# The slot weights of a mixture-of-experts stage, computed with the probabilities as TensorE weights

### What does this kernel compute?

```python
def _L0_ffn_ref(x, Wr, W1, b1, W2, b2):          # x: 8 x 256 x 128, layer-normed
    capacity = int(T / E * CAP_FACTOR)           # 40 slots for each of 8 experts
    probs = softmax(x @ Wr, axis=-1)
    topk_probs, topk_experts = top_k(probs, 2)
    ...
    pos = ...                                    # place of a token in its expert's queue
    keep = pos < capacity
    buf = buf.at[e_flat, b_idx, pos_c].add(x_rep * keep)
    h = relu(buf @ W1 + b1)
    y = h @ W2 + b2
    y_tok = y[e_flat, b_idx, pos_c] * keep * p_flat
    return y_tok.reshape(B, T, K, C).sum(axis=2)

x = x + 0.5 * _L0_ffn_ref(_layernorm(x), ...)
x = x + _L0_attn_ref(_layernorm(x), ...)         # squared scores, causal, 16 heads
x = x + 0.5 * _L0_ffn_ref(_layernorm(x), ...)
```

### What was edited?

The roles in `pw` are exchanged. The probabilities of a batch become the weights: `p16` now has four blocks of eight columns (high part, low part, two blocks of zeros), 32 columns in all. The one-hot rows of 320 slots move past them, and the four batches write to four groups of 32 rows of one bank. VectorE multiplies the bank (128 x 320) with `prow` by a broadcast, which keeps in each row the slots of that row's expert, and writes `pm` to SBUF. A new stage `pv` has TensorE sum the rows: for each slot tile, `pm` as f32 weights by the four columns of `pbatch`, one column per batch. VectorE then copies the 12 columns to `pslot`. `pv` takes a bank of its own. GpSimd builds `pgrid` and `pbatch` in place of `pmask`, and VectorE reduces `pgrid` to `prow` once, in the first `pw`.

The places of the stages in the lists: on TensorE `pw.0.0 pv.0.0`; `pw.0.1 qk.0.1.0 qk.0.1.1 pv.0.1`; `pw.1.0 dph.1.1.2 dpl.1.1.2 pv.1.0`; `pw.1.1 down.1.1.0 down.1.1.1 pv.1.1`. On VectorE `pv` follows `pw` at once in all four units; in the second unit both come after `qk.0.1.1`.

```diff
-        p16 = sb("p16", [P, GT, 2, E], f16)
+        p16 = sb("p16", [P, GT, 4, E], f16)
...
-        pmask = sb("pmask", [P, GB * KT * 2 * E])
+        pgrid = sb("pgrid", [P, P // E, E])
+        prow = sb("prow", [P, E])
+        pbatch = sb("pbatch", [P, GB])
+        pm = sb("pm", [P, SP_])
...
                 elif kind == "pw":
-                    _, l, g = s
                     if n == 0:
                         dve.wait_ge(consts_made, 2)
+                        link(dve.tensor_reduce(prow[:, :], pgrid[:, :, :].rearrange("p i e -> p e i"), AX.X, ALU.max))
                     wait_ready(dve, s)
-                    pm = yp[:, 0, 0:GB * KT * 2 * E]
-                    if before(DVE_ORDER, s, "yt"):
-                        dve.wait_ge(yl_ready, before(DVE_ORDER, s, "yt"))
-                    dve.tensor_tensor(pm, bank(s)[:, 0:GB * KT * 2 * E], pmask[:, :], ALU.mult).then_inc(taken(s), 1)
+                    dve.tensor_tensor(pm[:, 0:SLOTS].rearrange("p (e c) -> p e c", e=E),
+                                      bank(s)[:, 0:SLOTS].rearrange("p (e c) -> p e c", e=E),
+                                      prow[:, :].unsqueeze(2).broadcast_to([P, E, CAP]), ALU.mult).then_inc(taken(s), 1)
+                elif kind == "pv":
+                    wait_ready(dve, s)
+                    dve.tensor_copy(pslot[:, parity(*s[1:]), :].rearrange("p (b k) -> p b k", k=KT),
+                                    bank(s)[:, 0:KT * GB].rearrange("p (k b) -> p b k", b=GB)).then_inc(taken(s), 1)
                     wait_taken(dve, s)
-                    link(dve.tensor_reduce(pslot[:, parity(l, g), :], pm.rearrange("p (s a) -> p s a", a=2 * E), AX.X, ALU.add))
...
-                    for i in range(GB):
-                        for k in range(KT):
-                            o = (i * KT + k) * 2 * E
-                            for t in range(TT):
-                                last = mm(m[:, o:o + 2 * E], oh[:, parity(*s[1:]), TT * i + t, k * P:(k + 1) * P],
-                                          p16[:, TT * i + t, :, :], start=(t == 0), stop=(t == TT - 1))
+                    for t in range(TT):
+                        for i in range(GB):
+                            row = P // GB * i
+                            last = mm(m[row:row + P // GB, 0:SLOTS], p16[:, TT * i + t, :, :],
+                                      oh[:, parity(*s[1:]), TT * i + t, 0:SLOTS], start=(t == 0), stop=(t == TT - 1))
+                elif kind == "pv":
+                    wait_taken(pe, ("pw",) + s[1:])
+                    for k in range(KT):
+                        last = mm(m[:, k * GB:(k + 1) * GB], pm[:, k * P:(k + 1) * P], pbatch[:, :], start=True, stop=True)
```

More of the change, by code:

```diff
@@ L69 @@
              ("xe", 0), ("xe", 1), ("xe", 3), ("xe", 4), ("xe", 5)}
-MISC = ("wc", "rx", "rl", "bt", "xt", "lg", "ps", "pw", "dph", "dpl", "yt", "cb", "qk", "v", "ox", "oT", "wo")
+MISC = ("wc", "rx", "rl", "bt", "xt", "lg", "ps", "pw", "pv", "dph", "dpl", "yt", "cb", "qk", "v", "ox", "oT", "wo")
 def stages(text):
@@ L82 @@
 lg.0.1.0 xt.0.3 up.0.0.5 lg.0.1.1 down.0.0.2 down.0.0.3 down.0.0.4 ps.0.1 up.0.0.6 up.0.0.7 down.0.0.5
[L83 to L88, removed]
+dph.0.1.0 dpl.0.1.0 dph.0.1.1 dpl.0.1.1 down.0.0.6 dph.0.1.2 dpl.0.1.2 dph.0.1.3 dpl.0.1.3 pw.0.0 pv.0.0
+yt.0.0.0 down.0.0.7 up.0.1.0 yt.0.0.1 yt.0.0.2 up.0.1.1 up.0.1.2 down.0.1.0 cb.0.0.0 cb.0.0.1 cb.0.0.2
+up.0.1.3 up.0.1.4 down.0.1.1 cb.0.0.3 down.0.1.2 xt.1.0 down.0.1.3 qk.0.0.0 qk.0.0.1 pw.0.1 qk.0.1.0 qk.0.1.1
+pv.0.1 v.0 up.0.1.5 up.0.1.6 yt.0.1.0 down.0.1.4 down.0.1.5 up.0.1.7 v.1 down.0.1.6 down.0.1.7 xt.1.1 yt.0.1.1
+yt.0.1.2 qk.1.0.0 qk.1.0.1 qk.1.1.0 qk.1.1.1 sc.0.0 sc.0.1 v.2 cb.0.1.0 cb.0.1.1 sc.0.2 sc.0.3 cb.0.1.2 sc.0.4
+v.3 av.0.0 sc.0.5 sc.0.6 cb.0.1.3 sc.0.7 av.0.1 sc.1.0 sc.1.1 av.0.2 sc.1.2 xt.1.2 sc.1.3 av.0.3 sc.1.4 sc.1.5
 av.1.0 av.1.1 sc.1.6 sc.1.7 v.4 qk.2.0.0 ox.0 sc.2.0 sc.2.1 av.1.2 sc.2.2 oT.0 qk.2.0.1 qk.2.1.0 qk.2.1.1
@@ L98 @@
 up.1.0.4 down.1.0.2 xt.2.3 up.1.0.5 lg.1.1.1 down.1.0.3 down.1.0.4 up.1.0.6 down.1.0.5 ps.1.1 up.1.0.7
[L99 to L102, removed]
+down.1.0.6 dph.1.1.0 down.1.0.7 dpl.1.1.0 dph.1.1.1 dpl.1.1.1 pw.1.0 dph.1.1.2 dpl.1.1.2 pv.1.0 dph.1.1.3
+dpl.1.1.3 yt.1.0.0 yt.1.0.1 up.1.1.0 up.1.1.1 yt.1.0.2 up.1.1.2 pw.1.1 down.1.1.0 down.1.1.1 pv.1.1 up.1.1.3
+cb.1.0.0 cb.1.0.1 cb.1.0.2 cb.1.0.3 up.1.1.4 down.1.1.2 up.1.1.5 down.1.1.3 down.1.1.4 up.1.1.6 down.1.1.5
+up.1.1.7 yt.1.1.0 down.1.1.6 down.1.1.7 yt.1.1.1 yt.1.1.2 yt.1.1.3 ca.1.1 cb.1.1.0 cb.1.1.1 cb.1.1.2 cb.1.1.3
 """)
@@ L128 @@
 ln1.0.3 xt.0.2 lnx.0.3 ln2.0.3 xt.0.3 lg.0.1.0 lg.0.1.1 c1.0.1 c2.0.1 ps.0.1 dpl.0.1.0 dpl.0.1.1 sm.0.0
[L129 to L139, removed]
+dpl.0.1.2 dpl.0.1.3 pw.0.0 pv.0.0 yt.0.0.0 sm.0.1 yl.0.0.0 yt.0.0.1 yt.0.0.2 yl.0.0.1 yl.0.0.2 cb.0.0.0
+cb.0.0.1 ln1.1.0 cb.0.0.2 lnx.1.0 ln2.1.0 cb.0.0.3 xt.1.0 ln1.1.1 qk.0.0.0 qk.0.0.1 qk.0.1.0 qk.0.1.1 pw.0.1
+pv.0.1 v.0 yt.0.1.0 yl.0.1.0 lnx.1.1 ln2.1.1 xt.1.1 yt.0.1.1 yt.0.1.2 yl.0.1.1 yl.0.1.2 qk.1.0.0 qk.1.0.1
+qk.1.1.0 qk.1.1.1 cb.0.1.0 cb.0.1.1 ln1.1.2 lnx.1.2 ln2.1.2 cb.0.1.2 cb.0.1.3 ln1.1.3 xt.1.2 v.4 ox.0 qk.2.0.0
+lnx.1.3 qk.2.0.1 qk.2.1.0 qk.2.1.1 wo.0 ox.1 ln2.1.3 xe.2.0 v.5 xe.2.1 ox.2 xt.1.3 wo.1 ln1.2.0 qk.3.0.0
+qk.3.0.1 qk.3.1.0 qk.3.1.1 wo.2 ox.3 lnx.2.0 ln2.2.0 wo.3 ln1.2.1 xt.2.0 lnx.2.1 ln2.2.1 ox.4 lg.1.0.0 xt.2.1
+lg.1.0.1 c1.1.0 c2.1.0 ox.5 wo.4 xe.6.0 ps.1.0 wo.5 xe.6.1 ln1.2.2 ox.6 xe.7.0 lnx.2.2 xe.7.1 ln2.2.2 ox.7
+wo.6 xt.2.2 sm.1.0 lg.1.1.0 wo.7 ln1.2.3 lnx.2.3 ln2.2.3 xt.2.3 lg.1.1.1 c1.1.1 c2.1.1 ps.1.1 dpl.1.1.0
+dpl.1.1.1 pw.1.0 pv.1.0 dpl.1.1.2 dpl.1.1.3 yt.1.0.0 sm.1.1 yl.1.0.0 yt.1.0.1 yt.1.0.2 yl.1.0.1 yl.1.0.2
+pw.1.1 pv.1.1 cb.1.0.0 cb.1.0.1 cb.1.0.2 cb.1.0.3 yt.1.1.0 yl.1.1.0 yt.1.1.1 yt.1.1.2 yl.1.1.1 yt.1.1.3
+yl.1.1.2 yl.1.1.3 cb.1.1.0 cb.1.1.1 cb.1.1.2 cb.1.1.3
 """)
@@ L521, in _ @@
             pool.memset(oh[:, :, :, SLOTS:], 0.0)
-            pm = pmask[:, :].rearrange("p (b k a e) -> p b k a e", b=GB, k=KT, a=2)
-            link(pool.memset(pmask[:, :], 1.0))
-            link(pool.affine_select(out=pm, in_=pm, pattern=[[0, GB], [P, KT], [0, 2], [-CAP, E]],
+            pool.memset(pm[:, SLOTS:], 0.0)
+            pool.memset(p16[:, :, 2:, :], 0.0)
+            link(pool.memset(pgrid[:, :, :], 0.0))
+            pool.affine_select(out=pgrid[:, :, :], in_=pgrid[:, :, :], pattern=[[-E, P // E], [-1, E]],
+                               compare_op=ALU.not_equal, fill=1.0, base=0, channel_multiplier=1)
+            link(pool.memset(pbatch[:, :], 1.0))
+            link(pool.affine_select(out=pbatch[:, :], in_=pbatch[:, :], pattern=[[-P // GB, GB]],
                                     compare_op=ALU.is_ge, fill=0.0, base=0, channel_multiplier=1))
-            last = pool.affine_select(out=pm, in_=pm, pattern=[[0, GB], [-P, KT], [0, 2], [CAP, E]],
-                                      compare_op=ALU.is_gt, fill=0.0, base=CAP, channel_multiplier=-1)
+            last = pool.affine_select(out=pbatch[:, :], in_=pbatch[:, :], pattern=[[P // GB, GB]],
+                                      compare_op=ALU.is_gt, fill=0.0, base=P // GB, channel_multiplier=-1)
             last.then_inc(consts_made, 1)
```

### What does the profiler show before the change?

The page is one execution under the profiler, slowest core; times in us unless marked ns, Lnnn a source line. Parts: engine busy times, 40 slices in busy tenths (PEclk is TensorE's granted clock), DMA queues, the critical chain, the costliest instruction groups (busy, mean ns, idle before and its releaser), DMA issues.

```text
span 192.0 us, 5891 instructions
## 1 busy us (share of the span) xinstructions
PE 176.9 (92%) x2253; PEld 141.2 (74%) x2253; DVE 140.6 (73%) x400; ACT 149.8 (78%) x357; POOL 64.7 (34%) x102
## 2 busy tenths in 40 slices
PE   7986888899999999998999999989999999999962
PEld 7963787789988957554675565555599998999952
DVE  0799988888868688929666699799888578750262
ACT  3688698769686869998979999989978687956830
POOL 8906628000000005865475577778400000000000
PEclk9999999999999999999999999999999999999998
DMA  5999920170005499479756937624400008021003
GB/s 136 317 327 322 198 55 0 23 144 0 3 0 166 143 223 250 124 211 226 208 143 172 246 110 211 173 55 84 84 3 0 3 0 164 3 59 55 0 5 109
DMA packets 34284, 22.82 MB, mean 119 GB/s; under 512 B 14248, under 2 KB 31184, under 8 KB 34256
## 3 DMA queue, kind: packets, MB, share of 16 engines
q1 hardware_dynamic: 34112, 22.44, 46.4%
q10 hardware_dynamic: 144, 0.00, 0.0%
HBM read 14.05 MB, written 5.24 MB: 100 GB/s over the span
## 4 chain that ended last, share of the span: by engine, by line
PE 53%; DVE 18%; DMA 11%; SPq 9%; issue 3%; ACT 3%; DVEq 0%; POOL 0%; ACTq 0%; POOLq 0%
PE psB L1007 14%; DMA qk_parts<-qk 7%; SPq L472 5%; PE psB L1077 4%; PE psB L983 4%; DMA stack<-qk_parts 4%; PE psS L888 3%; PE psS L889 3%; PE psS L890 3%; DVE xn L723 3%; PE psB L898 2%; SPq L469 2%; PE psS L1060 2%; PE psB L1016 2%; PE psS L907 2%
## 5 line engine op out<-in xcount | busy, mean ns | idle before, releaser
L554 POOL TENSOR_SCALAR_AFFINE_SELECT amat<-amat 128x512 f32<-128x512 f32 x64 | 44.3, 696 | 59.7 <-ACT amat L637 58.3
L637 ACT ACTIVATE amat<-psS 128x768 f32<-128x768 f32 x64 | 49.3, 818 | 4.3 <-PE psS L1062 3.8
L608 ACT ACTIVATE hid<-psS,biasT 128x160 f32<-128x160 f32 x128 | 39.4, 399 | 10.5 <-PE psB L1007 8.3
L1007 PE MATMUL psB<-hid,w 128*128 128x160 f32 x256 | 40.1, 304 | 0.7 <-issue 0.5
L1007 PEld LDWEIGHTS psB<-hid,w 128*128 128x128 f32 x256 | 35.6, 190 | 1.4 <-issue 0.9
L888 PE MATMUL psS<-xe,w 128*128 128x160 f16 x128 | 27.2, 233 | 1.3 <-DVE xe L343 1.3
L890 PE MATMUL psS<-xe,w 128*128 128x160 f16 x128 | 27.2, 233 | 0.0
L889 PE MATMUL psS<-xe,w 128*128 128x160 f16 x128 | 27.2, 233 | 0.0
L1077 PE MATMUL psB<-amat,vst 128*32 128x256 f32 x256 | 20.3, 388 | 0.7 <-DVE x L857 0.6
L723 DVE TENSOR_SCALAR xn<-x,meanvar,rstd 128x128 f32<-128x128 f32 x40 | 16.8, 482 | 0.4
L1060 PE MATMUL psS<-stack 64*128 64x256 f16 x128 | 15.7, 276 | 1.1 <-DMA stack<-qk_parts 0.8
(11 more groups left out here) (151 smaller groups left out, 356.8 us busy)
## 6 DMA issues: line engine op xcount, KB each, us to landing
qk_parts<-qk SPq DMA_DIRECT2D x16, 256.0 KB, 5.0
stack<-qk_parts SPq DMA_DIRECT2D x16, 256.0 KB, 3.7
stack<-qk_parts SPq DMA_DIRECT2D x32, 128.0 KB, 3.7
amat<-in_L_ffn_W SPq DMA_DIRECT2D x8, 256.0 KB, 5.6
w<-in_L_ffn_W SPq DMA_DIRECT2D x8, 256.0 KB, 5.7
x<-in_L_attn_hidden_states SPq DMA_DIRECT2D x4, 256.0 KB, 4.4
out<-x SPq DMA_DIRECT2D x8, 128.0 KB, 1.9
amat<-in_L_attn_Wq SPq DMA_DIRECT2D x1, 128.0 KB, 5.3
```

Source lines behind the costliest of these rows:

```text
L554: pool.affine_select(out=d, in_=d, pattern=[[0, 2], [0, 2], [1, P]], compare_op=ALU.is_ge, fill=0.0, base=0, channel_multiplier=-1).then_i ...
L608: ins = act.activation(hid[:, n % 2, c, :], psS[:, wide_slot(s) + c // 2, (c % 2) * GS:(c % 2 + 1) * GS], ACT.Relu, bias=biasT[:, e * HC + ...
L637: act.activation(amat[:, n % A_RING, :, :], psS[:, wide_slot(s):wide_slot(s) + 2, 0:T + P], ACT.Square)\
L1007: ins = mm(bank(s)[:, 0:GS], w2[:, e, c, :], hid[:, n % 2, c, :], start=(c == 0), stop=(c == HC - 1))
```

### What were the times without the change?

| What | Value |
|---|---|
| TensorE busy | 176.9 us, 92% of the span |
| VectorE busy | 140.6 us, 73% |
| ScalarE busy | 149.8 us, 78% |
| Chain that ended last | TensorE 53%, VectorE 18%, DMA 11%, the queue of SyncE 9% |
| L1007, second FFN product, f32, 160 columns | 256 matmuls, 40.1 us busy |
| L827, VectorE, slot weights times 128x512 from PSUM | 13 instructions, mean 645 ns |
| Granted TensorE clock | 0.997 of full speed |

### What did the forecast say?

The prediction took TensorE, with its fixed stage order, to bound the kernel, its wait for VectorE deciding. Unit terms +1.2, +2.0, +0.4 and +1.2 gave +4.8 us, taken as +4.1 after absorption: 197.5 us, range 195.0 to 199.3.

### What happened to the run time?

New time over old: 1.0349, so slower.

The changed kernel took 200.84 us (median of 11 runs, 199.75 to 201.53) against 194.04 us of the kernel before (10 runs): slower, ratio 1.0349, 95% interval 1.0318 to 1.0381. A second measurement of the same two kernels gave 1.040 (1.0322 to 1.0478), 201.34 against 193.81 us.

A forecast was written before the change was run, and what follows sets the result against it.

The forecast's parts named there:

- The new weight product costs TensorE no more than the old: TensorE, each unit: eight 320-column matmuls with 32-column weights take 0.35 us, replacing 24 matmuls of 0.59 us.
- The mask takes about 0.5 us: VectorE, between the new pair of TensorE stages: masking 320 columns takes about 0.5 us, between 0.36 for 192 and 0.65 for 512.
- The sum product takes 0.3 us, or 0.45 after a stall: TensorE, behind the mask: three f32 products take 0.3 us, from eight in 0.82 us, or 0.45 after a stall.
- The stalls by unit (+1.2, +2.0, +0.4 and +1.2 us): TensorE's delay around VectorE's mask in units one to four: +1.2, +2.0, +0.4 and +1.2 us, sum +4.8.
- Part of the 4.8 us is absorbed in the attention stage, 4.1 us are left: Attention stage, where stack loads set the pace: it may absorb some of the +4.8 us, leaving +4.1 us.
- The forecast's strongest way to a smaller loss: Transfers between 60 and 87 us hide the second unit's stall: +2.2 us, 195.6 us; chance of within 2% 0.43.

### Why was the prediction wrong?

The way was right, slower, and so was the reason, a new round trip from TensorE to VectorE and back; the size was not. Forecast were 197.5 us, at most 199.3; the kernel took 200.84 us, 6.8 us more than before. Of the 3.3 us between, 0.7 are the kernel before, which took 194.04 us beside the changed one and not the 193.36 that the forecast started from. The rest is a sum product sized too small, 0.7 us that were to be absorbed and were not, and a fall of TensorE's clock that the forecast put at nothing.

The main cause is the round trip. TensorE now stands at the sum product until VectorE has masked the 128 x 320 bank. It stood there for 3.5 us in three of the four units (each of the two FFN stages is done in two units of four batches). Waits at the same places, put into the kernel before without any of the new work, lengthened its trace by 0.60 us in the first unit, 1.94 in the second and its attention stage and 0.67 in the last two, 3.2 us in all; by the median of its runs that kernel was about 1.8 us slower than the kernel before. In the second unit the standing still also lowered TensorE's granted clock to 0.50, that is 1.2 of 2.4 GHz, for about 3.5 us, which is worth up to 1.7 us; with the wait filled by 30 matmuls of no use the clock stayed at 1.00. Masking earlier in that unit, by moving one entry of VectorE's list, took away wait and low clock together: from the second weight product to the third the kernel then took 103.65 us and not 106.87. The second cause is the f32 product that sums the rows, 0.80 us in each unit, of which the cheaper weight product gives back 0.20.

Step by step:

- *The new weight product costs TensorE no more than the old: right.* Eight matmuls with 32-column weights in four groups took 0.39 us in the chain, forecast 0.35, before 0.59 for 24.
- *The mask takes about 0.5 us: right.* 0.48 to 0.50 us.
- *The sum product takes 0.3 us, or 0.45 after a stall: mis-sized.* It took 0.80 us. The forecast had read eight records of an earlier f32 product, 0.82 us, as eight products, but each f32 product stands in the trace as two matmuls with two weight loads: three products are six records. Read so, the same row gives 0.6 us, and the last 0.2 us are dearer records, 0.13 us each against 0.10 there. With the operands in f16 the same step took 0.21 us, and the first unit and the last two became shorter by 0.54 and 1.18 us. Four times 0.35 to 0.5 us, 1.4 to 2 us in all, were missing in the forecast's sum for this. The Trainium skill's "TensorE: Matmul & The Clock Gate", section "Weight-path perf modes — Fast Weight Load (FWL) and DoubleRow", says that the fast load of weights is off for FP32; the trace agrees, with 192 ns for a recorded f32 load of 128x128 and 95 ns for the f16 one.
- *The stalls by unit (+1.2, +2.0, +0.4 and +1.2 us): right in the first two but for the sum product, lucky in the fourth.* Measured were +1.61 in the first, where the sum product makes up the difference, and +2.3 in the last two together, where 1.6 was forecast. In the second unit TensorE stood for the forecast 2 us (1.93 in the records). By the timelines the third unit grew by 1.0 us: the sum product, and 0.23 us more in which TensorE stood for VectorE's copies. In the fourth TensorE stood for 0.46 us and not the 0.9 that the forecast's own times give, so its +1.2 was met by two errors that cancel.
- *Part of the 4.8 us is absorbed in the attention stage, 4.1 us are left: wrong for the kernel as it ran.* Nothing was absorbed: TensorE waited for the loads of q and k there for 1.1 us, against 0.8 before. With the second wait filled, so that the clock held, the list of waits had none for these loads, and the second unit with its attention stage grew by 1.86 us where the wait, the sum product and the saving of the weight product give 2.5: about the 0.7 us that the forecast took off, in one execution. The forecast's strongest way to a smaller loss, that transfers between 60 and 87 us hide the whole stall, did not come: the second set of stores of q and k began 14.7 us behind the second weight product before, 18.6 in the changed kernel and 15.2 with the mask moved, so they moved along with TensorE.
- *What the forecast didn't have: the clock.* It costed the wait as time in which TensorE does nothing, and all work behind it at full speed. In the trace the work behind it ran at half speed from about 63.5 to 67 us. The Trainium skill's "TensorE: Matmul & The Clock Gate", section "Part 1: The HAM clock gate", says that the array's clock is set by how busy TensorE has been recently, with 1.2 GHz as the lower state; the trace agrees, with a granted clock of 0.50.

The terms: at full clock 3.5 us of waits and 4 x 0.80 us of sum products, less 4 x 0.20 us that the weight product saves, make 5.9 us; with up to 1.7 us of low clock it is 7.6 us. From the first unit's weights to the fourth's the profiled execution grew by 8.25 us. Of the 0.65 us between, 0.3 are the longer wait for the loads of q and k and 0.2 the longer wait for VectorE's copies in the third unit. The median of the runs grew by 6.8 us, in a second measurement by 7.5; why less than the trace stays open. So does the clock's part on average: the two runs whose clock didn't fall took 199.98 us in the mean, the nine others 200.95 in the median, 1.0 us apart, but in the second measurement a run at full clock took 202.79 us. Moving the mask and using f16 together gave a ratio of 1.018, no more than either alone on another chip (1.019 and 1.017). In its profile TensorE stood 1.9 us for the loads of a later batch, and the clock fell there; of its four runs two kept the full clock and took 196.5 us, 1.8 us less than the two others.

### What carries over to other kernels?

When a change swaps multiplications for a second pass through another engine, look up where that engine is in its own list at that moment: the round trip costs what is still ahead of the masking there, not the 0.5 us of the masking. Put the other engine's step ahead of whatever it would otherwise sit behind, or enough work between the two TensorE stages, before counting what the new product saves. For tiny f32 products count the recorded matmuls and loads, two of each per product, and see whether the operands are exact in f16, as here, where each entry of the masked bank is a single f16 part of a probability.

### What did the runs show of the hardware that was not expected?

- TensorE's clock fell after it had stood 1.93 us (2.39 us without a weight load) at the second unit, ran at 0.50 for about 3.5 us although it was busy again, and then came back; in another execution it was low for 6.8 us. It did not fall after a wait of 1.1 us in the first unit, nor after 1.7 us with the waits alone; in the run with both edits it fell in the attention stage, after 1.9 us of waiting for a load. No limit follows from these.
- Four groups of 32-column weights run side by side: eight matmuls of 320 columns took 0.39 us, eight with 128-column weights 1.09 us.
- An f32 product of 128x128 weights with only four moving columns took 0.27 us (0.80 us for three), nearly four times the 0.07 us of the same in f16.
